# One converting transfer for each slab of indices, with rows of 4096 integers in place of 2048

## The diff under test

The integers of a slab are laid out as 128 rows of 8 chunks by 512 columns (4096 integers, 16 KB read and 8 KB written), in place of two halves of 128 rows with 2048. One transfer and one semaphore serve a slab. The next-to-last slab still comes in two halves, and the last one in its four parts; both are cut out of the long rows. VectorE and TensorE wait for the whole slab, and TensorE no longer starts on the first four chunks when they have landed.

```diff
--- before.py
+++ after.py
@@ -110,7 +110,8 @@
         product_banks = [r[:, 2 * h:2 * h + 2, :].rearrange("p t (a e) -> p (t a) e", e=E)
                          for r in (acts[1], acts[0], gens, dirs) for h in range(2)]
 
-        landed = [[sem(f"x_landed_{r}_{h}") for h in range(2)] for r in range(RING)]
+        landed = [sem(f"x_landed_{r}") for r in range(RING)]
+        next_landed = [sem(f"x_next_to_last_landed_{h}") for h in range(2)]
         last_landed = [sem(f"x_last_landed_{i}") for i in range(len(LAST_PARTS))]
         w_landed = [sem(f"w_landed_{i}") for i in range(2)]
         tail_landed, rate_landed, small_landed = sem("tail_landed"), sem("rate_landed"), sem("small_landed")
@@ -157,16 +158,15 @@
             is_wide = sp.value_load(wide[0:1, 0:1], min_val=0, max_val=1)
             for q in range(NQ):
                 sp.wait_ge(out_done[q], 16)
-            halves = x_stream.rearrange("n h p c -> (n h) p c")
             with sp.If(is_wide == 1):
                 with sp.Fori(0, NQ) as q:
                     sp.wait_ge(wide_merged, past(3 * q))
                     sp.dma_start(wide_tail_raw, x_dirtail[:, bass.ds(q * COLS, COLS)]).then_inc(wide_tail_landed, 16)
-                    with sp.Fori(0, 2 * SLABS) as i:
-                        half = sp.snap(q * 2 * SLABS + i)
-                        for j in range(HALF):
-                            sp.wait_ge(wide_used, half * HALF + j + 1)
-                            sp.dma_start(wide_raw, halves[bass.ds(half, 1), :, j * COLS:(j + 1) * COLS].rearrange("s p n -> (s p) n")
+                    with sp.Fori(0, SLABS) as s:
+                        slab = sp.snap(q * SLABS + s)
+                        for j in range(SLAB):
+                            sp.wait_ge(wide_used, slab * SLAB + j + 1)
+                            sp.dma_start(wide_raw, x_stream[bass.ds(slab, 1), :, j * COLS:(j + 1) * COLS].rearrange("s p n -> (s p) n")
                                          ).then_inc(wide_landed, 16)
                     sp.wait_ge(wide_merged, past(3 * q + 3))
                     sp.dma_start(rows(q), out_sb[:, 0, :, :]).then_inc(wide_stored, 16)
@@ -176,9 +176,7 @@
         @block.gpsimd
         def _(pool):
             def load(n):
-                for h in range(2):
-                    nc.gpsimd.dma_start(ring[:, n % RING, h * HALF * COLS:(h + 1) * HALF * COLS], x_stream[n, h]
-                                        ).then_inc(landed[n % RING][h], 16)
+                nc.gpsimd.dma_start(ring[:, n % RING, :], x_stream[n]).then_inc(landed[n % RING], 16)
 
             load(0)
             nc.gpsimd.dma_start(tail_bf[:, :], x_dirtail[:, :]).then_inc(tail_landed, 16)
@@ -193,13 +191,16 @@
                     pool.wait_ge(used, q * (SLABS - 1) + s + 1)
                 pool.wait_ge(checked, n - RING + 1)
 
-            for n in range(RING, TOTAL - 1):
+            for n in range(RING, TOTAL - 2):
                 wait_free(n)
                 load(n)
+            wait_free(TOTAL - 2)
+            for h in range(2):
+                nc.gpsimd.dma_start(ring[:, RING - 2, h * HALF * COLS:(h + 1) * HALF * COLS],
+                                    x_stream[TOTAL - 2, :, h * HALF * COLS:(h + 1) * HALF * COLS]).then_inc(next_landed[h], 16)
             wait_free(TOTAL - 1)
             for i, (lo, hi) in enumerate(LAST_PARTS):
-                h, at = lo // HALF, lo % HALF
-                nc.gpsimd.dma_start(ring[:, RING - 1, lo * COLS:hi * COLS], x_stream[TOTAL - 1, h, :, at * COLS:(at + hi - lo) * COLS]
+                nc.gpsimd.dma_start(ring[:, RING - 1, lo * COLS:hi * COLS], x_stream[TOTAL - 1, :, lo * COLS:hi * COLS]
                                     ).then_inc(last_landed[i], 16)
 
         @block.scalar
@@ -309,8 +310,11 @@
                 nc.vector.tensor_tensor(out_sb[:, q % 2, :, :], so_far, term[:, :, :], ALU.add).then_inc(merged, 1)
 
             def check(n):
-                for h in range(2):
-                    dve.wait_ge(landed[n % RING][h], 16 * (n // RING) + 16)
+                if n == TOTAL - 2:
+                    for h in range(2):
+                        dve.wait_ge(next_landed[h], 16)
+                else:
+                    dve.wait_ge(landed[n % RING], 16 * (n // RING) + 16)
                 if n:
                     dve.wait_ge(checked, n)
                 else:
@@ -420,8 +424,11 @@
                             for i, (lo, hi) in enumerate(LAST_PARTS):
                                 if lo == j:
                                     pe.wait_ge(last_landed[i], 16)
-                        elif j % HALF == 0:
-                            pe.wait_ge(landed[s][j // HALF], 16 * q + 16)
+                        elif n == TOTAL - 2:
+                            if j % HALF == 0:
+                                pe.wait_ge(next_landed[j // HALF], 16)
+                        elif j == 0:
+                            pe.wait_ge(landed[s], 16 * q + 16)
                         if q == 0:
                             pe.wait_ge(lo_done, (c + W_STREAM) // GROUP + 1)
                         if c < SHARED:
@@ -495,8 +502,8 @@
     x[full_d:full_d + ACT_TAIL] = a["r_actors_idx"][:, full_a:].T
     x[full_d + GENRE_AT:full_d + GENRE_AT + GENRES] = a["r_genre_idx"].T
     x[full_d + P:] = a["r_actors_idx"][:, 0:full_a].T
-    x = columns(x).reshape(SLABS, 2, HALF, P, NQ, COLS).transpose(4, 0, 1, 3, 2, 5)
-    stream = np.ascontiguousarray(x).reshape(TOTAL, 2, P, HALF * COLS)
+    x = columns(x).reshape(SLABS, SLAB, P, NQ, COLS).transpose(3, 0, 2, 1, 4)
+    stream = np.ascontiguousarray(x).reshape(TOTAL, P, SLAB * COLS)
     w = np.zeros((WSLOTS, E, P), a["L0_rec_W_actor"].dtype)
     w[W_GENRE, :, GENRE_AT:GENRE_AT + GENRES] = a["L0_rec_W_genre"]
     w[W_DIRTAIL, :, 0:DIR_TAIL] = a["L0_rec_W_director"][:, full_d:]
```

## What the kernel has to compute

```python
def _multihot_emb(idx_int, W):
    x = idx_int.astype(jnp.float32)
    emb = jnp.einsum('bv,ev->be', x, W)
    return emb / jnp.sum(x, axis=1, keepdims=True)

rate_emb = emb_rate[rate_idx]                            # rate_idx: (2048,), 0 to 5
genre_emb = _multihot_emb(genre_idx, W_genre)            # (2048, 25) integers
director_emb = _multihot_emb(director_idx, W_director)   # (2048, 2186) integers
actors_emb = _multihot_emb(actors_idx, W_actor)          # (2048, 8030) integers
feats = jnp.concatenate((rate_emb, genre_emb, director_emb, actors_emb), axis=1)
return jnp.einsum('bf,ef->be', feats, W_lin) + b_lin     # (2048, 64)
```

## Where the time went without the edit

| | |
|---|---|
| median of 3 runs | 217.06 us (217.01 to 217.6) |
| profiled execution, its own time | 217.34 us |
| its span in the trace | 215.7 us |
| PE / DVE / ACT / POOL busy | 142.5 / 139.3 / 18.8 / 44.4 us |
| packets of the converting queue (q0) | 11840, 41.99 MB |
| read from HBM | 86.97 MB, 406 GB/s over the span |

### One profiled run, no edit

The page is one execution under the profiler, slowest core; times in us unless marked ns, Lnnn a source line. Parts: engine busy times, 40 slices in busy tenths (PEclk is TensorE's granted clock), DMA queues, the critical chain, the costliest instruction groups (busy, mean ns, idle before and its releaser), DMA issues.

```text
span 215.7 us, 3313 instructions
## 1 busy us (share of the span) xinstructions
PE 142.5 (66%) x1436; PEld 125.8 (58%) x1436; DVE 139.3 (65%) x130; ACT 18.8 (9%) x32; POOL 44.4 (21%) x88
## 2 busy tenths in 40 slices
PE   0749799999775656665566665566665665566662
PEld 0649799999664545554455554455554455455561
DVE  6408999999998448855545547745553844674484
ACT  2317710100000000000000000000000000000035
POOL 7930000242343111111112222111113000000000
PEclk9967999679999999999999999999999999999997
DMA  6999999999999999999999999999999999999970
GB/s 188 369 255 214 213 213 217 210 216 213 214 212 215 217 219 213 214 211 215 212 215 213 216 218 214 212 215 214 211 217 210 216 220 213 213 216 210 218 144 24
DMA packets 12874, 45.72 MB, mean 212 GB/s; under 512 B 1452, under 2 KB 2220, under 8 KB 12726
## 3 DMA queue, kind: packets, MB, share of 16 engines
q0 software_dynamic: 11840, 41.99, 97.2%
q1 hardware_dynamic: 1020, 3.53, 4.5%
HBM read 86.97 MB, written 0.52 MB: 406 GB/s over the span
## 4 chain that ended last, share of the span: by engine, by line
DMA 68%; DVE 22%; issue 3%; PE 2%; ACT 2%; POOL 0%; SPq 0%; DVEq 0%; ACTq 0%; POOLq 0%
DMA ring<-x_stream 63%; DVE seen L318 13%; DMA w<-w_pairs 6%; DVE w_rest L266 2%; DVE w_parts L257 2%; ACT junk L226 2%; PE acts L400 2%; DVE onehot L279 1%; PE gens L400 1%; DVE sums L294 1%; DVE rate_i L281 1%; DVE seen L288 1%; ACT junk L237 1%; DVE rate_i L277 1%; DVE onehot L274 1%
## 5 line engine op out<-in xcount | busy, mean ns | idle before, releaser
L318 DVE TENSOR_TENSOR seen<-seen,ring 128x2048 uint32<-128x2048 uint32 x39 | 89.4, 2292 | 60.1 <-DMA ring<-x_stream 59.1
L379 PE MATMUL acts<-w_parts,ring 128*128 128x193 bf16 x1008 | 96.0, 251 | 44.6 <-DMA ring<-x_stream 44.6
L379 PEld LDWEIGHTS acts<-w_parts,ring 128*128 128x128 bf16 x1008 | 83.9, 99 | 56.0 <-DMA ring<-x_stream 55.5
L180 POOL DMA_DIRECT2D ring<-x_stream x78 | 41.5, 552 | 116.5 <-DVE seen L318 112.6
L379 PE MATMUL dirs<-w_parts,ring 128*128 128x193 bf16 x272 | 25.5, 247 | 13.5 <-DMA ring<-x_stream 13.5
L379 PEld LDWEIGHTS dirs<-w_parts,ring 128*128 128x128 bf16 x272 | 21.9, 97 | 17.1 <-DMA ring<-x_stream 16.9
L226 ACT ACTIVATE junk<-ring,minus_one 128x512 bf16<-128x512 uint16 (+1 forms) x3 | 3.4, 1149 | 166.4 <-DMA ring<-x_stream 166.3
L400 PE MATMUL acts<-small_sb,w 128*128 128x128 f32 x50 | 9.1, 358 | 4.5 <-DMA w<-w_pairs 4.5
L400 PEld LDWEIGHTS acts<-small_sb,w 128*128 128x128 f32 x50 | 8.5, 267 | 4.9 <-DMA w<-w_pairs 4.6
L266 DVE TENSOR_TENSOR w_rest<-acts,w_parts 128x512 f32<-128x512 f32 (+1 forms) x7 | 4.4, 635 | 8.7 <-ACT w_parts L214 8.4
L257 DVE TENSOR_TENSOR w_parts<-w_rest,w_parts 128x512 bf16<-128x512 f32 (+1 forms) x11 | 7.0, 646 | 0.0
(11 more groups left out here) (49 smaller groups left out, 48.7 us busy)
## 6 DMA issues: line engine op xcount, KB each, us to landing
ring<-x_stream POOLq DMA_DIRECT2D x79, 512.0 KB, 44.2
w<-w_pairs SPq DMA_DIRECT2D x1, 2048.0 KB, 12.1
w<-w_pairs SPq DMA_DIRECT2D x1, 576.0 KB, 4.1
out<-out_sb SPq DMA_DIRECT2D x4, 128.0 KB, 7.0
small_sb<-small SPq DMA_DIRECT2D x1, 259.0 KB, 4.2
ring<-x_stream POOLq DMA_DIRECT2D x1, 256.0 KB, 46.0
ring<-x_stream POOLq DMA_DIRECT2D x2, 128.0 KB, 46.2
rate_i<-rate SPq DMA_DIRECT2D x1, 48.0 KB
```

The lines of the kernel that those rows point to most:

```text
L180: nc.gpsimd.dma_start(ring[:, n % RING, h * HALF * COLS:(h + 1) * HALF * COLS], x_stream[n, h]).then_inc(landed[n % RING][h], 16)
L318: nc.vector.tensor_tensor(seen[:, :], seen[:, :], ring[:, n % RING, :].bitcast(U32), ALU.bitwise_or).then_inc(checked, 1)
L379: return nc.tensor.matmul(region[:, t, 0:MOVING], entries, w_parts[0:rows, slot, 0:MOVING], start=start and t % 2 == 0, stop=stop, skip_gr ...
```

## Forecast, written ahead of the run

The transfer stream was taken to bound the kernel: 0.045 us saved a slab, times 38, is 1.7 us, and 217.06 - 1.7 gives 215.4 us, range 213.2 to 217.5, with chance 0.66 for faster.

## Measured

New time over old: 0.9928, so faster.

The changed kernel takes 215.63 us (median of 4 runs, 215.2 to 216.0), against 217.09 us (217.01 to 217.6) for the one before. The ratio is 0.9928, 95% interval 0.9916 to 0.9941: faster by 0.7%.

What follows compares the result with a forecast made beforehand.

Steps and rivals of the forecast that it cites:

- The price of a packet: End of the old kernel: 256 more rows and two more completions cost about 0.09 us; estimated 0.045 us a slab.
- the three pieces at the end: Second half of the last slab, in three transfers with 384 shorter rows for 128: 2.55 us against 2.46.
- The sum: Whole stream: 0.045 us a slab times 38 is 1.7 us, and 217.06 - 1.7 gives 215.4 us.
- The two rivals: Transfer queue: longer rows handled less well, 219.0 us (slower: 0.12), or rows cut as before, 217.0 us (within 0.3%: 0.22).
- All of it on the path: Slab stream: the whole 1.7 us shortens the time, as the chain is DMA for 63%.
- the queue never starves: Slab loads: a load is queued 44.2 us before it lands, nine slabs deep, so nothing starves.
- What follows the last slab: Kernel end: the last two slabs come in their old pieces, so what follows the last landing keeps its length.
- TensorE work 3.0 us of each 4.92 between slabs: TensorE in the stream: it waits for a whole slab, then works 3.0 us of the 4.92 between slabs.
- a slot comes free: Ring slots: one comes free about 0.7 us later than by VectorE's 2.29 us check, off the path.

## Afterwards

### Why the prediction was right, and where it missed

**The main cause.** The kernel is bound by its transfer queue, and the change takes 144 packets a slab out of it at equal bytes: 128 rows, worth about 0.030 us, and a second transfer with its 16 completion packets, worth about 0.019 us. Each part was measured by itself. In the mean of the 24 intervals between VectorE's checks of slabs 13 and 37, the kernel before has a slab every 4.994 us. With the long rows but two transfers of 64 rows, slabs came every 4.963 us (0.031 less). With the short rows but one transfer, they came every 4.975 us (0.019 less), and the kernel took 216.59 us against 217.19 of the kernel before, measured beside it. Both together, in the changed kernel, give 4.946 us (0.048 less). The parts add up, 0.031 + 0.019 = 0.050. Twice the rows of before, 512 of 1024 integers a slab, took 0.057 us more for 256 rows and brought the kernel to 219.85 us. The new layout in memory alone, with the old transfers, took 217.22 us and gave nothing.

**The price of a packet was read at the right place.** The prediction took it from the end of the old kernel, where half a slab in three transfers landed 0.09 us later than a half in one, for 256 more rows and two more completions. By the prices measured since, it should be 2 x 0.030 + 2 x 0.019 = 0.10 us, and all seven kernels show 2.53 to 2.55 us from the last slab's first matmul to that of its last part. Half of it was forecast for a slab, 0.045 us; 0.048 was measured. The forecast did not split rows from completions. Shared evenly by packets, 16 of 144, the completion would be worth a ninth of it, 0.005 us: it costs about four times as much. The forecast needed no split, since the three pieces at the end have rows and completions in the change's own proportion; it took for granted that shorter rows have the same price, which the kernel with rows of 1024 integers bears out, while the 512 of the last two pieces were not tried by themselves.

**The sum.** Forecast were 38 x 0.045 = 1.7 us and 215.4 us; the last slab's first matmul started 1.65 us earlier (206.55 for 208.20; 38 x 0.048 would be 1.8, but up to slab 13 only 0.57 us of 0.67 were gained), and the median fell by 1.46 us to 215.63. The remaining 0.2 us is within what executions of one kernel differ by: the interval of the ratio allows a gain of 1.3 to 1.8 us. Nor did the time outside the span grow by it. The profiled execution of before had a span of 215.7 us, but the median of 22 others was 215.4, and that of the changed kernel's four is 213.8, 1.6 us less; the times are longer than the spans by 1.75 and 1.82 us on average.

**The two rivals.** Neither came. If the queue handled the longer rows 1% less well, a slab would take longer, and it takes 0.048 us less. (The forecast named 219.0 us for it; 38 slabs at 0.049 us more give 218.9.) If it cut a row into the pieces of before, 11840 packets would have passed, and it was 6368.

**All of it on the path.** The forecast that the queue never starves held: the DMA share stays at 1.03 to 1.04 from 20 to 180 us, and a load was issued a median 44.3 us before it landed (44.2 before). What follows the last slab kept its length, 2.55 us from its first matmul to that of its last part.

**What was missed, at no cost.** The forecast had TensorE work 3.0 us of each 4.92 between slabs, as if at the clock of before, and did not foresee the clock. From 60 to 200 us its granted clock fell from 1.00 to 0.87, between the two levels of 2.4 and 1.2 GHz, and its busy time there rose from 86.9 to 100.0 us. The window before and then after (the last three numbers are the granted clock, the DMA share and GB/s):

```profile
60.00:200.00 140.00, 86.93 (x920) 73.76 (x920) 82.90 (x66) 0.00 (x0) 25.40 (x48) 1.00 1.06 214
...
60.00:200.00 140.00, 100.00 (x930) 90.00 (x931) 85.65 (x68) 0.00 (x0) 14.84 (x28) 0.87 1.03 216
```

Three bursts of 32 matmuls each show how it falls and returns:

```profile
90.20 2.85 PE L383 MATMUL acts<-w_parts,ring 128*128 128x193 bf16 x32 [2.02 <-DMA ring<-x_stream]
95.06 4.49 PE L383 MATMUL acts<-w_parts,ring 128*128 128x193 bf16 x32 [2.00 <-DMA ring<-x_stream]
99.93 2.85 PE L383 MATMUL acts<-w_parts,ring 128*128 128x193 bf16 x32 [0.37 <-DMA ring<-x_stream]
```

The first burst still runs at 2.4 GHz after 2.02 us of idling. Then come 2 us of idling again, the clock drops to 1.2 GHz just after the next burst has begun, and this burst takes 4.49 us, which leaves 0.37 us of idling; towards its end the clock comes back. The windows of the same stretch:

```profile
92.00:93.00 1.00, 1.00 (x13) 0.82 (x10) 0.47 (x1) 0.00 (x0) 0.00 (x0) 1.00 0.94 197
93.00:95.00 2.00, 0.06 (x1) 0.00 (x0) 0.00 (x0) 0.00 (x0) 0.53 (x1) 1.00 1.06 221
95.00:96.00 1.00, 0.94 (x7) 0.90 (x8) 0.96 (x1) 0.00 (x0) 0.00 (x0) 0.63 0.98 205
96.00:97.00 1.00, 1.00 (x9) 0.92 (x7) 1.00 (x1) 0.00 (x0) 0.00 (x0) 0.50 1.17 246
...
98.00:99.00 1.00, 1.00 (x10) 0.95 (x9) 0.00 (x0) 0.00 (x0) 0.00 (x0) 0.66 0.95 197
99.00:100.00 1.00, 0.63 (x8) 0.40 (x6) 0.09 (x1) 0.00 (x0) 0.15 (x1) 1.00 1.10 229
```

The kernels whose TensorE waits for whole slabs all show it (0.87 with short rows in one transfer, 0.85 with long rows in two transfers from the start, 0.87 with two from slab 10 on), and those that work by halves stay at 1.00 (half-length rows, and the new layout with the old transfers), so it comes from waiting for whole slabs, not from the rows. Not every such wait lowers the clock: from 120 to 140 us the changed kernel's stayed at 0.99. The Trainium skill, "TensorE: Matmul & The Clock Gate", section "HAM oscillation — how this bites in real kernels", describes a kernel whose TensorE waits for data between bursts and starts each burst at the slow clock. There the bursts are shorter than the waits; here the clock fell although a burst at full clock, 2.85 us, is longer than the 2.0 us of waiting, and it fell at some of the bursts only. It costs nothing here, because even the slow burst ends before the next slab, but it leaves 0.4 us of slack where the forecast counted 1.9, and a slot comes free up to 2.2 us after VectorE's check (4.49 against 2.29 us) where the forecast had 0.7.

**Weights later.** The first weight transfer lands 14.7 us after its issue in place of 12.1, with the slabs' longer rows in the other queue beside it. VectorE then starts on the slabs later, and the load of slab 10, which reuses the first slot, goes out at 42.74 us in place of 40.48. That is still 22.7 us before TensorE starts on that slab at 65.44 us, and the DMA share shows no gap. The forecast left this out; it cost nothing.

### What to carry to other kernels

Where the trace shows every engine waiting for one deep transfer queue, count its packets, rows and completions apart, and price them where the kernel itself cuts a transfer in unequal pieces: in this saturated queue their cost added up in proportion to their number, at rows of 4 to 16 KB read too. Merge transfers only while the consumer keeps slack, and look at TensorE's granted clock afterwards, since coarser arrivals can halve it for whole bursts; here 0.4 us of slack was left. And read a kernel's start apart from its steady state: long rows in two transfers a slab made the stream faster per slab than before (4.963 us against 4.994), and yet the kernel was not faster (217.46 us against 217.19), by what was lost at the start, beside the weights.

### What the runs showed of the hardware that was not expected

- In a saturated converting queue, 8 more rows on each of the 16 engines cost 0.029 to 0.031 us, an estimated 3.7 ns a row, whether the row reads 4, 8 or 16 KB. The Trainium skill, "DMA: Bandwidth & Descriptors", section "Why small descriptors are slow (HBM only)", has a fixed overhead of about 3 cycles a packet inside the engine, by the 850 MHz that its section "Specifications" gives for the fabric at SBUF an estimated 3.5 ns; that agrees in size. The page calls it worthwhile to join descriptors into a packet only at 256 B and less; here the rows themselves were made longer, and at 4 KB written that still gained 0.031 us a slab.
- A second transfer with its completion costs about 0.02 us behind a full queue, as much as five rows on each engine (0.019 by removing it, 0.017 to 0.022 by adding it).
- The 64-row transfers lose throughput at the start, beside the loads of the weights. With all slabs so split, the engines moved 270, 303 and 254 GB/s in the three windows from 6 to 12 us, and slab 13 was 1.98 us late in the profiled execution; with only the first ten slabs whole these were 324, 340 and 303 GB/s, and the lag was gone. How much is lost varies, with ten executions from 216.69 to 218.04 us. The Trainium skill, same page, section "Rules for kernel authors", advises one transfer over 128 partitions in place of two over disjoint halves; the kernels with two transfers for all slabs and from slab 10 on agree, with 217.46 and 216.19 us against 215.63. Why the loss arises at the start only is not shown: whether from the smaller transfers, the halves of the partitions or the order in which the queues take turns was not tried.
- The first weight transfer, in another queue, landed after 11.1 us beside rows of 1024 integers, 11.4 to 12.1 beside 2048, and 14.2 to 16.8 beside 4096. The stores of the output, in that queue too, landed after a median 5.7, 6.7 to 7.0, and 8.8 to 9.4 us. So longer rows in one queue held up the other in all seven kernels.
